# Decoder layer on one core: inputs transposed in front of the first scores, or inside the first batch's steps

## The edit

Only the tokens of batch 0, the first half of Q and the first half of K are transposed in front. The projections y0 and y1 (heads 0 to 3) follow, with the flag between them. y2 and y3, and the transposes of the second halves of Q and K, of V and of the other batches' tokens, are items of batch 0, in steps 0, 1, 6 and 8; ctx and s-rows go to step 3, y4 and y5 too. The loads are put in another order and spread otherwise over the two issuing queues, and the mask's scaling goes from VectorE to GpSimd. Q is loaded into a buffer that is not y_T. The diff, cut to its core:

```diff
-        q_raw = y_T[:, 0:4, :].rearrange("p a b -> p (a b)").rearrange("p (j d) -> p j d", j=8)
+        q_raw = z_T[:, 4:8, :].rearrange("p a b -> p (a b)").rearrange("p (j d) -> p j d", j=8)
...
-        BEFORE = ["next-y0", "next-y1", "next-y2", "next-y3"]
-        STEP_FIRST = {t: [n for n in STEP_ITEMS.get(t, []) if n not in OF_LAST] for t in range(H)}
-        for t, name in ((0, "s-rows"), (2, "s-xw"), (5, "s-o0"), (6, "s-o1"), (11, "s-mask0"), (12, "s-mask1")):
-            STEP_FIRST[t].append(name)
+        BEFORE = ["next-y0", "next-y1"]
+        STEP_FIRST = {0: ["y2", "y3"], 1: ["s-q1", "s-k1", "s-v0", "s-v1"], 2: ["v0", "v2", "s-xw"],
+                      3: ["y4", "y5", "ctx", "s-rows"], 4: ["k0", "k1"], 5: ["s-o0"], 6: ["s-o1", "s-x0"], 7: ["cv"],
+                      8: ["s-x1"], 9: ["y6", "y7"], 10: ["v1", "v3"], 11: ["s-mask0"], 12: ["s-mask1"],
+                      13: STEP_ITEMS[13], 14: STEP_ITEMS[14]}
...
-        by = lambda n: "act" if n.replace("next-", "")[0] == "v" or n in ("ctx", "xt", "s-rows", "s-o0") else "dve"
...
+            sp.dma_start(x_n[:, 0:QT, :], xv[:, 0:QT, :]).then_inc(ld_x, 16)
             for n in range(2):
-                sp.dma_start(q_raw[:, 4 * n:4 * n + 4, :], half(aQ, n)).then_inc(ld_qk[n], 16)
-            sp.dma_start(x_n[:, 0:4, :], xv[:, 0:4, :]).then_inc(ld_x, 16)
-            sp.dma_start(x_n[:, 4:8, :], xv[:, 4:8, :]).then_inc(ld_x, 16)
-            sp.dma_start(mask_raw[:, :, :], mask.rearrange("a b (t p) k -> p (a b t) k", p=P)).then_inc(ld_mask, 16)
+                sp.dma_start(q_raw[:, 4 * n:4 * n + 4, :], half(aQ, n)).then_inc(ld_q[n], 16)
+            sp.dma_start(causal[:, :], c_causal).then_inc(ld_ca, 16)
             sp.dma_start(v_raw, aV.rearrange("(j two) h m -> (two h) j m", two=2)).then_inc(ld_v, 16)
-            sp.dma_start(causal[:, :], c_causal).then_inc(ld_ca, 16)
...
             sp.dma_start(o_raw, aO).then_inc(ld_o, 16)
+            sp.dma_start(x_n[:, QT:, :], xv[:, QT:, :]).then_inc(ld_xr, 16)
...
             pool.memset(neghalf[:, :], -0.5).then_inc(consts_ready, 1)
+            pool.wait_ge(ld_mask, 16)
+            nc.gpsimd.tensor_scalar(maskb[:, :, :], mask_raw[:, :, :], NEG_MASK, None, ALU.mult).then_inc(maskb_ready, 1)
...
-            for n in range(2):
-                act.dma_start(k_raw[:, 4 * n:4 * n + 4, :], half(aK, n)).then_inc(ld_qk[n], 16)
             act.dma_start(ident[:, :], c_ident).then_inc(ld_id, 16)
+            act.dma_start(k_raw[:, 0:4, :], half(aK, 0)).then_inc(ld_k[0], 16)
+            act.dma_start(mask_raw[:, :, :], mask.rearrange("a b (t p) k -> p (a b t) k", p=P)).then_inc(ld_mask, 16)
+            act.dma_start(k_raw[:, 4:8, :], half(aK, 1)).then_inc(ld_k[1], 16)
...
-            def take(n, dst, src):
-                act.wait_ge(setup_ready, n + 1)
-                nc.scalar.activation(dst, src, ACT.Copy).then_inc(setup_act, 1)
-
-            take(1, qk_T[:, 4:8, :], banks[1].rearrange("p (a c) -> p a c", a=4))
-            take(3, qk_T[:, 12:16, :], banks[3].rearrange("p (a c) -> p a c", a=4))
-            take(5, x_T[:, 512:1024], banks[5])
-            take(7, v_T[:, 512:1024], banks[7])
+            act.wait_ge(setup_ready, 3)
+            nc.scalar.activation(qk_T[:, 8:12, :], psS[1].rearrange("p (a c) -> p a c", a=4),
+                                 ACT.Copy).then_inc(setup_act, 1)
...
-
-            pe.wait_ge(ld_id, 16)
-            for n in range(4):
-                pe.wait_ge(ld_qk[n % 2], 32)
-                transposes(n, lambda c: (q_raw, k_raw)[n // 2][:, 4 * (n % 2) + c, :])
-            pe.wait_ge(ld_x, 32)
-            for n in range(4, 6):
-                transposes(n, lambda c: x_n[:, 4 * (n - 4) + c, :])
-            pe.wait_ge(ld_v, 16)
-            for n in range(6, 8):
-                transposes(n, lambda c: v_raw[:, 4 * (n - 6) + c, :])
-
-            pe.wait_ge(open_ready, 1)
-            pe.wait_ge(setup_dve, 2)
-            nc.tensor.matmul(banks[2][0:1, 0:1], open_row[:, 1:2], open_row[:, 1:2], start=True,
-                             stop=True).then_inc(open_summed, 1)
-
-            pe.wait_ge(setup_act, 4)
-            pe.wait_ge(setup_dve, 4)
-            pe.wait_ge(flag_ready, 1)
-            pe.sem_inc(pv_ready, 8)
...
+            pe.wait_ge(ld_id, 16)
+            pe.wait_ge(ld_x, 16)
+            transposes(psS[2], QT, lambda c: x_n[:, c, :])
+            pe.wait_ge(ld_q[0], 16)
+            transposes(psS[0], 4, lambda c: q_raw[:, c, :])
+            pe.wait_ge(ld_k[0], 16)
+            transposes(psS[1], 4, lambda c: k_raw[:, c, :])
+            pe.wait_ge(setup_dve, 2)
+            pe.wait_ge(setup_act, 1)
+            y_proj(0, 0, ps[0])
+
+            pe.wait_ge(open_ready, 1)
+            nc.tensor.matmul(psT[0:1, 0:1], open_row[:, 1:2], open_row[:, 1:2], start=True,
+                             stop=True).then_inc(open_summed, 1)
+            y_proj(0, 1, ps[1])
+            pe.wait_ge(flag_ready, 1)
+            pe.sem_inc(pv_ready, 8)
+            pe.sem_inc(prob_T_ready, 4)
...
                 if name[0] == "y":
+                    if pl.first and name == "y4":
+                        pe.wait_ge(proj_dve, pl.emptied("s-q1"))
+                        pe.wait_ge(proj_act, pl.emptied("s-k1"))
                     y_proj(b, int(name[1]), bank)
                 elif name[0] == "v":
                     if name == "v0":
                         pe.wait_ge(xb_ready, b + 1)
+                        if pl.first:
+                            pe.wait_ge(proj_act, pl.emptied("s-v0"))
...
+                elif name in ("s-q1", "s-k1"):
+                    pe.wait_ge((ld_q if name == "s-q1" else ld_k)[1], 16)
+                    turn_four(bank, lambda c: (q_raw if name == "s-q1" else k_raw)[:, 4 + c, :])
+                elif name in ("s-v0", "s-v1"):
+                    pe.wait_ge(ld_v, 16)
+                    turn_four(bank, lambda c: v_raw[:, 4 * int(name[-1]) + c, :])
+                elif name == "s-x0":
+                    pe.wait_ge(ld_xr, 16)
+                    turn_four(bank, lambda c: x_n[:, QT + c, :])
+                elif name == "s-x1":
+                    for c in range(2):
+                        last = nc.tensor.transpose(bank[:, c * P:(c + 1) * P], x_n[:, QT + 4 + c, :], ident[:, :])
                     last.then_inc(proj_ready, 1)
...
                 elif pl.first:
-                    pe.wait_ge(proj_dve, h // 2 + 2)
+                    pe.wait_ge(proj_dve, pl.emptied("y3") if h else 2)
...
-            y_proj(0, 0, ps[0])
-            y_proj(0, 1, ps[1])
-            pe.wait_ge(proj_dve, 1)
-            y_proj(0, 2, ps[0])
-            pe.wait_ge(proj_dve, 2)
-            y_proj(0, 3, ps[1])
...
-            take(0, qk_T[:, 0:4, :], banks[0].rearrange("p (a c) -> p a c", a=4))
-            take(2, qk_T[:, 8:12, :], banks[2].rearrange("p (a c) -> p a c", a=4))
-
-            dve.wait_ge(ld_mask, 16)
-            nc.vector.tensor_scalar(maskb[:, :, :], mask_raw[:, :, :], NEG_MASK, None, ALU.mult).then_inc(maskb_ready, 1)
+            dve.wait_ge(setup_ready, 1)
+            nc.vector.tensor_copy(x_T[:, 0:S], psS[2][:, 0:S]).then_inc(setup_dve, 1)
+            dve.wait_ge(setup_ready, 2)
+            nc.vector.tensor_copy(qk_T[:, 0:4, :], psS[0].rearrange("p (a c) -> p a c", a=4)).then_inc(setup_dve, 1)
+
             dve.wait_ge(maskb_ready, 1)
             nc.vector.tensor_reduce(open_row[:, 0:1], maskb[:, :, 0:(KT - 1) * P], AX.XY, ALU.max).then_inc(open_max, 1)
             dve.wait_ge(open_max, 1)
             nc.vector.tensor_scalar(open_row[:, 1:2], open_row[:, 0:1], -1.0, None, ALU.is_ge).then_inc(open_ready, 1)
-            take(4, x_T[:, 0:512], banks[4])
-            take(6, v_T[:, 0:512], banks[6])
-            dve.wait_ge(open_summed, 1)
-            nc.vector.tensor_copy(early_open[:, :], banks[2][0:1, 0:1]).then_inc(flag_ready, 1)
-
-            dve.wait_ge(ld_rows, 80)
-            pair = lambda v: v.rearrange("p (i two) -> p i two", two=2)
...
+                    if t == 1 and pl.first:
+                        dve.wait_ge(ld_rows, 80)
+                        pair = lambda v: v.rearrange("p (i two) -> p i two", two=2)
+                        for i in range(2):
+                            nc.vector.tensor_copy(pair(rows_s[:, :])[:, :, i],
+                                                  pair(rows[0:2, :])[:, :, 1 - i]).then_inc(rows_s_ready, 1)
...
             take_y(0, 1, ps[0])
+            dve.wait_ge(open_summed, 1)
+            nc.vector.tensor_copy(early_open[:, :], psT[0:1, 0:1]).then_inc(flag_ready, 1)
             take_y(1, 2, ps[1])
             copy_xb(0)
-            take_y(2, 3, ps[0])
-            take_y(3, 4, ps[1])
+            dve.wait_ge(ld_ca, 16)
+            dve.wait_ge(flag_ready, 1)
+            dve.sem_inc(masked, 4)
+            dve.sem_inc(row_max, 2)
 
             def program(plan):
                 body(Place(0, True, False), plan)
```

(68 more changed lines are left out.)

## The program it belongs to

```python
# x (4,256,128), ctx (4,512,128); Q, K, V (16,64,128); O (128,1024)
def _L0_attn_ref(x, Q, K, V, O):
    q = jnp.einsum('nhm,btm->bnth', Q, x)
    k = jnp.einsum('nhm,btm->bnth', K, x)
    v = jnp.einsum('nhm,btm->bnth', V, x)
    scores = jnp.einsum('bnqh,bnkh->bnqk', q, k)
    masked = jnp.where(causal, scores, -1e10)
    attn = jax.nn.softmax(masked, axis=-1)
    z = jnp.einsum('bnqk,bnkh->bnqh', attn, v)
    return jnp.einsum('ma,bqa->bqm', O, z.transpose(0, 2, 1, 3).reshape(4, 256, -1))

x = _layernorm(x + _L0_attn_ref(x, Q, K, V, O))
x = _layernorm(x + _L0_xattn_ref(x, ctx, ctx, Wq, bq, Wk, bk, Wv, bv, Wo, bo, mask))  # 16 heads of 8, rope, mask (256,512)
x = _layernorm(x + _L0_ffn_ref(x, norm_weight, gate_w, w1, b1, w2, b2))  # 8 experts, top 2
```

## Where the time went without the edit

| | before |
|---|---|
| median of 3 runs | 317.9 us (316.71 to 318.99) |
| profiled execution, its own time and its span | 317.95 us, span 316.2 us |
| TensorE busy, matmuls (PE) | 274.4 us, 87% |
| VectorE, ScalarE, GpSimd busy | 55%, 51%, 28% |
| mean granted TensorE clock | 0.968 |
| copy of a bank by VectorE, 128x512 (L834) | 687 ns |
| scaling of the mask, VectorE, 128x1024 (L809), start and length | 11.06 us, 0.68 us |
| maximum of the mask, VectorE, 128x768 (L811) | 11.78 us, 0.95 us |
| GpSimd's product over 128x256 in softmax (L490) | 616 ns |
| bytes moved by DMA up to 16 us | 4.28 MB, mean 268 GB/s |

### Profiler output for the unedited kernel

How to read it: one execution, slowest core, us unless ns; L and a number is a source line. 1 busy time by engine, 2 the same in 40 slices (tenths; PEclk the granted TensorE clock), 3 DMA queues, 4 the chain that set the end, 5 groups by cost and what they waited for, 6 DMA issues and landing times. The chain is left out here.

```text
span 316.2 us, 7099 instructions
## 1 busy us (share of the span) xinstructions
PE 274.4 (87%) x2200; PEld 206.5 (65%) x2200; DVE 174.1 (55%) x731; ACT 162.7 (51%) x456; POOL 89.7 (28%) x198
## 2 busy tenths in 40 slices
PE   0888899999999999999869479899895999999990
PEld 0865677686867868686767466566563376776690
DVE  0577546476785569476685047564665162333346
ACT  1337776777677676867622023346554643333420
POOL 0013534446343453436330120113233100000003
PEclk9999999999999999999979697999999899999997
DMA  8900100001012100301030001920000000000002
GB/s 222 319 9 11 38 15 0 10 20 35 2 60 50 33 17 0 100 19 34 3 93 10 7 6 39 270 64 6 1 0 7 1 1 2 0 0 2 0 0 66
DMA packets 23373, 12.43 MB, mean 39 GB/s; under 512 B 7362, under 2 KB 23077, under 8 KB 23333
## 3 DMA queue, kind: packets, MB, share of 16 engines
q1 hardware_dynamic: 22082, 11.38, 13.5%
q10 hardware_dynamic: 1254, 0.60, 0.7%
HBM read 10.18 MB, written 1.70 MB: 38 GB/s over the span
## 5 line engine op out<-in xcount | busy, mean ns | idle before, releaser
L488 POOL TENSOR_TENSOR prob<-prob,rinv 128x128 f32<-128x128 f32 x64 | 25.9, 404 | 99.7 <-DVE rinv L850 99.4
L490 POOL TENSOR_TENSOR prob<-prob,rinv 128x256 f32<-128x256 f32 x64 | 39.4, 616 | 0.0
L843 DVE CUSTOM_DVE_ANT_0 prob<-pd,causal 128x128 f32<-128x128 f32 x64 | 18.3, 285 | 33.5 <-PE pd L723 16.3
L629 PE MATMUL ps<-x_T,big 128*128 (+1 forms) x128 | 31.3, 386 | 2.3 <-ACT ctx_T L569 1.2
L541 ACT ACTIVATE prob<-prob,nmax 128x256 f32<-128x256 f32 x64 | 31.9, 498 | 0.0
L548 ACT ACTIVATE prob_T<-px 128x384 f32<-128x384 f32 x32 | 15.7, 490 | 28.3 <-PE px L735 28.2
L539 ACT ACTIVATE prob<-prob,nmax 128x128 f32<-128x128 f32 x64 | 25.3, 395 | 6.2 <-DVE nmax L845 6.2
L1112 PEld LDWEIGHTS pd<-k_op 128*128 128x128 f32 x224 | 26.3, 192 | 3.4 <-issue 2.9
L1217 DVE SCALAR_TENSOR_TENSOR k_op<-pd,comb,k_op 128x128 f32<-128x128 f32 x48 | 13.5, 344 | 26.9 <-PE pd L1112 26.9
L245 DVE TENSOR_REDUCE nmaxx<-ps 128x4 f32<-128x512 f32 x32 | 21.2, 688 | 11.1 <-PE ps L237 9.8
L1465 ACT ACTIVATE probx<-pd 128x1024 f32<-128x1024 f32 x16 | 16.4, 1025 | 20.6 <-PE pd L1563 20.6
(11 more groups left out here) (219 smaller groups left out, 607.4 us busy)
## 6 DMA issues: line engine op xcount, KB each, us to landing
q_op<-q_parts_d SPq DMA_DIRECT2D x12, 192.0 KB
big<-in_L_ffn_w SPq DMA_DIRECT2D x4, 512.0 KB, 7.6
k_op<-k_parts_d SPq DMA_DIRECT2D x36, 32.0 KB
q_parts_d<-q_parts SPq DMA_DIRECT2D x4, 192.0 KB, 1.9
y_T<-in_L_attn_Q SPq DMA_DIRECT2D x2, 256.0 KB, 4.1
z_T<-in_L_attn_K ACTq DMA_DIRECT2D x2, 256.0 KB, 4.8
x_n<-in_x SPq DMA_DIRECT2D x2, 256.0 KB, 6.2
big<-in_L_attn_V SPq DMA_DIRECT2D x1, 512.0 KB, 7.2
```

Source lines behind the costliest of these rows:

```text
L488: nc.gpsimd.tensor_tensor(prob[:, s, 0:P], prob[:, s, 0:P], rinv[:, s, 0:1].broadcast_to((P, P)), ALU.mult)
L490: nc.gpsimd.tensor_tensor(prob[:, s, P:3 * P], prob[:, s, P:3 * P], rinv[:, s, 1:2].broadcast_to((P, S)), ALU.mult).then_inc(prob_ready, 1)
L629: last = nc.tensor.matmul(bank[:, i * S:(i + 1) * S], qk_T[:, 8 * i + j, :], x_T[:, bass.ds(b * S, S)], start=True, stop=True)
```

## Forecast, written ahead of the run

TensorE was taken as the bound: first scores 6 us earlier at 12.5 us, then 7.6 + 4.3 + 1.5 us put head 4's at 25.9 us (26.06 before). About 0.6 us gained in sum: 317.3 us, between 314.8 and 320.0.

## Timing with the edit

Run time went up by 2.1%.

The changed kernel is slower. Its median is 323.79 us (323.04 to 327.49), beside 318.44 us (316.71 to 320.41) for the kernel before: a ratio of 1.0212, with a 95% interval of 1.0156 to 1.0268. The profiled execution took 324.27 us with a span of 322.5 us (before 317.95 and 316.2 us). At the same mean granted clock of TensorE (the share of its full speed that the chip's throttle allows), 0.973 to 0.974, eleven later executions of before have spans of 315.6 to 316.7 us, and three of the four of after have 321.0, 321.0 and 322.5 us.

A forecast was written before the change was run, and what follows sets the result against it.

The forecast's parts named there:

- What bounds the kernel: TensorE wherever the change puts work: busy 7.79 of 8.00 us from 42 to 50 us, 6.69 of 7.62 from 18.44 us.
- The work in front, at the durations of before: Ahead of the first scores: ten transposes, two projections at 0.97 us and the mask's sum, about 4.6 us of TensorE work.
- The mask on GpSimd: Ahead of the first scores: mask lands at about 7 us, scaling takes 1 to 2.5 us, flag at about 11.5 us.
- The stretch that takes up the moved work: Steps 0 to 3, first scores to head 4's: 7.6 us plus 4.3 us of moved work and 1.5 us of waits.
- The moved transposes, cheaper later: Transposes moved behind the front take 0.13 instead of 0.246 us each, which returns some of the time given back.
- The transposes of tokens in later steps: Transposes of x in steps 6 and 8 add up to 1 us, partly hidden.
- The strongest way to the other side: The mask's way over GpSimd and the alternation of two banks cost 2 to 3 us more; the kernel takes 320 us.

## Review

### Why the prediction was wrong

Measured was 323.79 us beside 318.44 us for the kernel before, 2.1% slower (1.6 to 2.7%); predicted were 317.3 us, between 314.8 and 320.0 us. The main cause is that TensorE ran at half its clock up to 19.14 us, through the work that now stands alone in front, the first scores and into the projections behind them. That costs head 4's scores about 3.0 us. The second is the mask's scaling on GpSimd, which costs them 2.1 us. Without both they would come 1.45 us earlier than before, with both they come 4.2 us later. In the changed kernel the scores of head 4 come at 30.25 instead of 26.06 us, and from head 8 on everything in self-attention is late by 4.4 us. With 20 useless transposes that only fill TensorE's pauses, they come at 26.60 us and the kernel takes 320.02 us (0.8% over before); with ten of them and the mask's scaling on VectorE, they come at 24.61 us and it takes 318.21 us, as long as before (ratio 0.9995, 0.9959 to 1.0031).

- **What bounds the kernel: right.** TensorE does. In a stretch of 40 us of self-attention it is busy 38.39 us in both kernels, and the delay of 4.4 us with which head 8's scores start is still 4.4 us at the last scores, at 156 us.
- **The work in front, at the durations of before: wrong, and this is the step that failed.** I took 0.97 us for one query or key projection of four heads (y0, y1 and so on) from a stretch in which TensorE had worked since 7.59 us almost without a pause. In the changed kernel it starts at 3.72 us and pauses for 0.77, 0.78, 1.98 and 0.78 us, for loads, copies and the mask. Its projections at 7.89 and 12.04 us take 2.05 and 2.08 us, the first heads' scores 2.86 us from start to start, and y2 with y3 2.66 us. With the pauses filled the same work takes 1.10, 1.13, 1.51 and 1.99 us. Leaving out y0, behind which TensorE waits for the mask anyway, that is 0.95 + 1.35 + 0.67 = 3.0 us on the path. A projection of 2.08 us is about twice one of 1.0, as 2.4 GHz is twice 1.2 GHz. The view of the granted clock says 1.00 in all these stretches only because the throttle's records begin with the rise to full clock: at 12.54 us in the kernel before, 19.14 us in the changed one, and 6.97 us with the pauses filled. The Trainium skill says in "TensorE: Matmul & The Clock Gate", section "What's actually happening", that throttled is the default state and activity releases it. These traces agree: filling the pauses brought the rise from 19.14 to 6.97 us and a projection from 2.05 to 1.10 us. The kernel before paid the same price on its first 24 transposes (0.22 to 0.25 us each, and 0.13 us for the last eight), at a time when the maximum of the mask, which the flag needs, was not ready before 12.73 us; the change put projections and scores there instead.
- **The mask on GpSimd: the mechanism was right, its size and its start too small.** I estimated 1 to 2.5 us from the landing at 7 us. It took 2.80 us from 7.90 us, beside 0.69 us on VectorE. With that one instruction on VectorE, head 4's scores come 2.12 us earlier, though in the kernel's time (323.27 beside 323.79 us) this can't be told from noise. The first scores came at 14.90 us where I had 12.5: 1.1 us of it are y1 at half pace, the rest the mask.
- **The stretch that takes up the moved work: right, once the pace is right.** I had 13.4 us from the first scores to head 4's, with 4.3 us of it for the moved work and 1.5 us for waits. It took 15.35 us at the slow pace, and 13.35 and 13.34 us in the two runs with the pauses filled. Of the 5.7 us over the old 7.62 us, 4.2 us are more busy time of TensorE and 1.5 us more idle time, and the longest single wait, 1.2 us, is for VectorE to empty a bank.
- **The moved transposes, cheaper later (0.13 instead of 0.246 us each): the sign was wrong in sum.** Sixteen moved transposes did get that cheap (0.66, 0.65 and 1.09 us for four, four and eight), but the slow share of the start did not shrink with them, it fell on dearer work. TensorE is busy 3.1 us longer up to head 4's scores. The transposes of tokens in later steps, for which I had up to 1 us, are not dear: from head 4's to head 8's scores the delay grows by 0.2 us, and then no more.
- **What I did not foresee, and can explain only in part.** In the profiled executions the span is 6.3 us longer (322.5 beside 316.2 us): 4.4 us at the end of self-attention, 1.3 us less in cross-attention, 1.1 us more at the border to the expert stage, 1.7 us more in that stage and 0.4 us behind it. The 1.7 us are a stretch from 268.31 to 271.72 us at a granted clock of 0.50, which before did not have. Two other executions of the changed kernel at the same mean clock have spans of 321.0 us, so the profiled one is 1.5 us above them. The border takes 8.67 instead of 7.59 us, by a pause of 3.98 instead of 2.74 us. The three variants of the changed kernel have a long border too (8.4 to 9.7 us), also the one that is as fast as before; but that one has a pause of only 2.64 us, and its border is long because the gate matmuls and the four behind them take 1.86 and 3.78 us. The kernel before, made as long in instructions, is not slower (0.9949 of it), but its one profiled execution (323.47 us, at a mean clock of 0.959) has a border of 8.96 us as well. So no run shows that the moved work causes it.
- **The strongest way to the other side, 320 us** by the mask and the banks, named the mask but not the pace, and so it stopped 3.8 us short of the measured time.

The one early start that was tried without moving work did not help either. With the identity and the mask loaded earlier in the kernel before, and the second half of K behind them, the first scores came at 19.40 instead of 18.44 us, for that front needs both halves of K, and the second landed at 9.25 us. Another order of loads might do better; none was run.

### What to carry to other kernels

Duration rows of a matmul hold only for what TensorE did just before them: when a change cuts a solid block of its work into pieces with waits between, take the first pieces at twice their time, and look in the trace for what fills the pauses. Work that is moved out of the front into steps in which the same engine is already busy isn't hidden, it is moved; what can be won is the idle time in front, and only if the steps have banks and copying engines to spare. An early flag is worth its fast engine: one instruction on the slower engine put head 4's scores off by 2.1 us, and among the runs with filled pauses the one with the instruction on VectorE (and ten filling transposes fewer) took 318.21 instead of 320.02 us.

### What the runs showed that I had not expected

- Short pauses are enough to keep TensorE slow: with three of 1.03, 0.78 and 0.78 us ahead of the first scores, and no wait for the mask, a projection still took 2.07 us. With ten small transposes in two of them and behind the second projection it took 1.13 us.
- GpSimd's scaling of 128x1024 one-byte values took 2.80 us, 4.1 times the 0.68 us of VectorE. Its product over 128x256 floats takes 0.616 us.
- Between executions of one and the same kernel the span follows the mean granted clock closely: the kernel before has 317.9 to 318.7 us at 0.963 to 0.964, 315.6 to 316.7 at 0.973 to 0.974, and 314.8 to 316.4 at 0.979. That mean leaves out the slow clock in front, as the throttle has no record there and it is counted as full speed. So spans compared at one mean clock still show what the front costs.
